# Work at the borders between the stages of an attention, linear attention and recurrence kernel is given another order

### Which function is being tuned?

```python
# layer 0: group norm, then attention over a 7x7 neighbourhood, 4 heads of 32 channels
x = x + _L0_conv_ref(_gn(x), w_qkv, b_qkv, rpb, w_proj, b_proj)
#   attn = softmax(q . k over the 49 neighbours + rpb bias); out = attn . v; out @ w_proj + b_proj
t = _to_tokens(x)                       # (2, 4096, 128)
# layer 1a: layer norm, then causal linear attention
t = t + _L1_attn_ref(_ln_t(t), attn_W, attn_b)
#   q, k = elu(q) + 1, elu(k) + 1
#   num = q . cumsum(k v^T); den = q . cumsum(k); num / den
# layer 1b: layer norm, product with W, batch norm, then a recurrence over all tokens
t = t + _L1_ffn_ref(_ln_t(t), ffn_W, ffn_V, gamma, beta)
#   y[t] = sigmoid(Wx[t] + y[t-1] @ V.T)
```

### Which lines change?

- Space for the probabilities is allotted ahead of the first stage, and half of the transposed x lies in it. The first stage shares its banks with the scores. Strips 0 and 1 are scored after the projections of groups 11 and 13, and biased and exponentiated within that stage (the second half of strip 1's exponentials remains behind it). GpSimd places keys and queries ahead of its last bias addition.
- GpSimd normalises groups 1, 2 and 3 of the linear attention. The second part of the norm has its root and its scales in step 0. VectorE combines queries and keys of group 0 ahead of the last strip's residual.
- The second norm's `AHEAD` goes from 4 to 6: groups 0 to 5 are normalised by ScalarE and GpSimd (two tiles each), and VectorE takes two tiles from group 6 on. It measures the first products ahead of the last statistics.

```diff
+            x_place = sb("x_place", [128, T])
+            PROBS = 4 * NH * KEYS
+            probs = x_place[:, 0:PROBS].rearrange("p (n g h k) -> p n g h k", n=2, g=2, h=NH)
+            negmax = x_place[:, PROBS:PROBS + 4 * NH].rearrange("p (n g h) -> p n g h", n=2, g=2)
...
+            ps_s = [pb(f"ps_s{i}", [128, 512]) for i in range(NH)]
+            scored = sem("scored")
...
+                ps_t, ps_g = ps_s[0:2], ps_s[2]
...
+                def x_cols(g):
+                    return (x_place, x_b)[g // GB][:, g % GB * G:(g % GB + 1) * G]
...
-                        pool.wait_ge(bias_built, 6)
-                        nc.gpsimd.tensor_tensor(bias_tab[:, :, :, 0].rearrange("p r c k -> p (r c) k"),
-                                                bias_tab[:, :, :, 0].rearrange("p r c k -> p (r c) k"),
-                                                toeplitz[:, 0:1].broadcast_to([128, 6, KEYS]), ALU.add)\
-                            .then_inc(bias_built, 1)
                         pool.wait_ge(k_border_set, 4 * B)
                         pool.wait_ge(q_out, 1)
                         for n in range(2):
                             place_keys(n)
                             place_queries(n)
+                        pool.wait_ge(bias_built, 6)
+                        nc.gpsimd.tensor_tensor(bias_tab[:, :, :, 0].rearrange("p r c k -> p (r c) k"),
+                                                bias_tab[:, :, :, 0].rearrange("p r c k -> p (r c) k"),
+                                                toeplitz[:, 0:1].broadcast_to([128, 6, KEYS]), ALU.add)\
+                            .then_inc(bias_built, 1)
...
+                            if g == NG - 5 or g == NG - 3:
+                                pe.wait_ge(weights1_ready, 1)
+                                pe.wait_ge(folded, B * FOLDS)
+                                score(pe, (g - NG + 5) // 2 - 1, (g - NG + 7) // 2 % 2)
...
+                            if NG - 4 <= g < NG - 1:
+                                exponential(act, (g - NG + 4) // 2, (g - NG + 4) % 2, range(NH))
...
+                            if g == NG - 5 or g == NG - 3:
+                                n = (g - NG + 5) // 2
+                                dve.wait_ge(bias_built, 7)
+                                dve.wait_ge(scored, n + 1)
+                                bias(n)
...
-            AHEAD = 4
+            AHEAD = 6
...
-                    for t in range(TG, 2 * TG):
-                        last = nc.gpsimd.tensor_scalar(z[:, 1, t - TG, :], res[:, t, :], ln_mean[:, t:t + 1],
-                                                       ln_rstd[:, t:t + 1], ALU.subtract, ALU.mult)
-                    last.then_inc(z_ready, 1)
+                    for g in range(1, POOL_GROUPS):
+                        if g >= 2:
+                            pool.wait_ge(z_turned, g - 1)
+                        for t in range(g * TG, (g + 1) * TG):
+                            last = nc.gpsimd.tensor_scalar(z[:, g % 2, t % TG, :], res[:, t, :], ln_mean[:, t:t + 1],
+                                                           ln_rstd[:, t:t + 1], ALU.subtract, ALU.mult)
+                        last.then_inc(z_ready, 1)
...
-                    for n in range(-1, 2):
-                        if n >= 1:
-                            turn_rest(n, n % 2)
-                        score(n, n % 2)
-                        if n >= 1:
-                            weigh(n, n % 2)
-                        if n >= 0:
-                            turn_main(n, n % 2)
+                    turn_main(0, 0)
+                    for n in range(1, 2):
+                        turn_rest(n, n % 2)
+                        score(pe, n, n % 2)
+                        weigh(n, n % 2)
+                        turn_main(n, n % 2)
...
-                        if isinstance(g, int) and g == 1:
+                        if is_first(g):
                             nc.scalar.preload_act_table(ACT.Sqrt)
                             layernorm_scalar(act, 0, 1)
                             nc.scalar.preload_act_table(ACT.Exp)
-                            act.wait_ge(ln_step[0], 2 * LN_STEPS)
+                        if isinstance(g, int) and g + 2 < POOL_GROUPS:
+                            return
                         if not is_last(g, 2):
                             normalise(g + 2, s)
                         elif not is_last(g):
                             nc.scalar.preload_act_table(ACT.Sqrt)
                             layernorm_scalar(act, 1, 0)
-                    steps(act, ahead, step)
+                    steps(act, ahead, step, lambda: act.wait_ge(ln_step[0], 2 * LN_STEPS))
...
-                    for n in range(STRIPS + 5):
-                        if n <= STRIPS:
+                    for n in range(STRIPS + 4):
+                        if 2 <= n <= STRIPS:
                             dve.wait_ge(scored, n + 1)
                         if n >= 5:
                             residual(n - 5)
-                        if n < STRIPS:
+                        if 2 <= n < STRIPS:
                             bias(n)
                         if 1 <= n <= STRIPS:
...
+                            dve.wait_ge(one_set, 1)
+                            dve.wait_ge(k_placed, STRIPS + 1)
+                            nc.vector.memset(kv[:, 1, TG, :], 0.0).then_inc(kv_zeroed, 1)
...
                         mask(g, s)
+                        if is_first(g):
+                            dve.wait_ge(measured, NT)
+                            layernorm_moments(dve, 0, 1)
...
                         sums(g, s)
                         if is_first(g):
-                            dve.wait_ge(measured, NT)
-                            layernorm_moments(dve, 0, 1)
-                        elif isinstance(g, int) and g == 1:
                             layernorm_scales(dve, 0, 1)
...
                         combine(0, 0)
+                        residual(STRIPS - 1)
                         values(0, 0)
+                        measure(STRIPS - 1)
+                        dve.wait_ge(kv_zeroed, 1)
...
                     outputs(NG - 1)
+                    product_statistics(0, 0)
+                    product_statistics(1, 1)
                     statistics(NG - 1)
+                    product_statistics(2, 0)
                     dve.wait_ge(stats_ready, NT)
                     layernorm_moments(dve, 1, 1)
-                    product_statistics(0, 0)
+                    normalise_tiles(nc.vector, AHEAD, V_TILES, zn_ready_v)
+                    product_statistics(3, 1)
                     layernorm_scales(dve, 1, 1)
-                    for g in range(NG):
-                        if AHEAD <= g + 2 < NG:
-                            normalise_tiles(nc.vector, g + 2, V_TILES, zn_ready_v)
-                        if g > 0:
-                            product_statistics(g, g % 2)
+                    for g in range(4, NG):
+                        if AHEAD < g + 3 < NG:
+                            normalise_tiles(nc.vector, g + 3, V_TILES, zn_ready_v)
+                        product_statistics(g, g % 2)
```

More of the change, by code:

```diff
@@ L208, in neighborhood_attention_linear_attention_rnn_kernel @@
             k_placed = sem("k_placed")
+            x_place = sb("x_place", [128, T])
+            PROBS = 4 * NH * KEYS
+            probs = x_place[:, 0:PROBS].rearrange("p (n g h k) -> p n g h k", n=2, g=2, h=NH)
+            negmax = x_place[:, PROBS:PROBS + 4 * NH].rearrange("p (n g h) -> p n g h", n=2, g=2)
+            pb = banks(whole)
+            ps_s = [pb(f"ps_s{i}", [128, 512]) for i in range(NH)]
+            scored = sem("scored")
+            biased = [sem(f"biased{i}") for i in range(2)]
@@ new lines, in neighborhood_attention_linear_attention_rnn_kernel, with score @@
+            exponentiated = [sem(f"exponentiated{g}") for g in range(2)]
+            BIASED = 8 * (1 + NH)
+            def score(pe, n, s):
+                pe.wait_ge(wp_in, 16)
+                wait(pe, biased[1], BIASED * (n + 1))
+                pe.wait_ge(k_placed, n + 2)
+                pe.wait_ge(q_placed, n + 2)
+                for g in range(2):
+                    for j in range(GBL):
+                        at = g * GBL + j
+                        for h in range(NH):
+                            hd = slice(h * HD, (h + 1) * HD)
+                            last = nc.tensor.matmul(
+                                ps_s[h][j * Q:(j + 1) * Q, g * KEYS:(g + 1) * KEYS],
+                                q_now[hd, 1 - s, at, :], k_now[hd, 1 - s, :, at * QC:at * QC + KC],
+                                start=True, stop=True, tile_position=(h * HD, j * Q))
+                last.then_inc(scored, 1)
@@ new lines, in bias @@
+            def bias(n):
+                r = n % SB
+                rows = 0 if r == 0 else 2 if r == SB - 1 else 1
+                for g in range(2):
+                    for h in range(NH):
```

(40 more changed lines are left out.)

### Where does the old version spend its time?

One profiled execution on the slowest core, in us unless ns is written; L12 is line 12 of the kernel. 1 busy time (PEld: TensorE's weight loads), 2 busy tenths in 40 slices (PEclk: granted clock), 3 DMA queues, 4 the chain that ended last, 5 costly groups with the idle time before them and its releaser, 6 DMA issues. The chain is left out here.

```text
span 422.4 us, 17480 instructions
## 1 busy us (share of the span) xinstructions
PE 386.8 (92%) x6813; PEld 318.1 (75%) x6813; DVE 284.5 (67%) x1290; ACT 287.3 (68%) x694; POOL 174.5 (41%) x282
## 2 busy tenths in 40 slices
PE   4899996789999999999866899999999879699996
PEld 3566665678889888888745788888888754399996
DVE  2833225579999999999857276768768987602334
ACT  3656556678888888888656667576776646467664
POOL 9594723445546555652322224334252655100000
PEclk9999998999999999999999899999999989989999
DMA  8986557655665756666000010100101065001224
GB/s 223 279 201 188 185 184 190 160 132 138 151 154 135 169 130 163 139 151 155 19 1 27 0 50 25 49 27 26 49 25 50 27 205 243 2 0 40 111 101 148
DMA packets 81090, 47.06 MB, mean 111 GB/s; under 512 B 22096, under 2 KB 76816, under 8 KB 80800
## 3 DMA queue, kind: packets, MB, share of 16 engines
q1 hardware_dynamic: 77952, 45.44, 39.2%
q0 software_dynamic: 1408, 0.71, 1.0%
q10 hardware_dynamic: 1696, 0.53, 0.6%
HBM read 29.34 MB, written 17.08 MB: 110 GB/s over the span
## 5 line engine op out<-in xcount | busy, mean ns | idle before, releaser
L1161 ACT ACTIVATE probs<-probs,negmax 128x140 f32<-128x140 f32 x256 | 84.0, 400 | 21.6 <-DVE negmax L1346 21.6
L1346 DVE CUSTOM_DVE_ANT_0 probs<-ps_s,bias_tab 128x140 f32<-128x140 f32 x256 | 59.5, 298 | 5.1 <-PE ps_s L945 5.1
L864 POOL TENSOR_SCALAR states<-states 128x512 f32<-128x512 f32 x15 | 22.4, 1495 | 79.1 <-ACT states L1216 79.1
L829 POOL COPY probs_rest<-probs 128x80 f32<-128x80 f32 x64 | 16.4, 256 | 63.6 <-ACT probs L1161 63.5
L945 PE MATMUL ps_s<-k_now,q_now 32*32 32x140 f32 x2112 | 37.6, 294 | 3.6 <-DVE negmax L1346 2.1
L968 PE MATMUL ps_o<-v_main,main_t 124*32 124x33 f32 x2048 | 31.1, 196 | 3.2 <-issue 3.2
L916 PE MATMUL ps_key<-ident,probs 128*124 128x128 f32 x256 | 34.0, 277 | 0.0
L968 PEld LDWEIGHTS ps_o<-v_main,main_t 124*32 124x32 f32 x2048 | 30.7, 110 | 3.5 <-issue 3.5
L945 PEld LDWEIGHTS ps_s<-k_now,q_now 32*32 32x32 f32 x2112 | 24.2, 104 | 11.7 <-issue 4.7
L916 PEld LDWEIGHTS ps_key<-ident,probs 128*124 128x124 f32 x256 | 29.3, 141 | 0.3 <-issue 0.2
L573 DVE TENSOR_TENSOR value_place<-ps_v,bv_n 128x512 f32<-128x512 f32 x16 | 11.1, 692 | 27.4 <-PE ps_v L421 27.4
(11 more groups left out here) (195 smaller groups left out, 1083.2 us busy)
## 6 DMA issues: line engine op xcount, KB each, us to landing
v_main<-v_windows SPq DMA_DIRECT2D x32, 528.0 KB
v_windows<-value_place SPq DMA_DIRECT2D x32, 132.0 KB
res<-in_x SPq DMA_DIRECT2D x16, 256.0 KB, 5.5
t_map<-res SPq DMA_DIRECT2D x16, 256.0 KB, 2.3
chunked<-t_map SPq DMA_DIRECT2D x2, 2048.0 KB, 9.4
out<-res SPq DMA_DIRECT2D x7, 512.0 KB, 2.7
v_windows<-value_place SPq DMA_DIRECT2D x32, 99.0 KB
v_rest<-v_windows SPq DMA_DIRECT2D x128, 16.5 KB
```

Source lines behind the costliest of these rows:

```text
L864: nc.gpsimd.tensor_scalar(expo[:, s, 0, :], expo[:, s, 0, :], 1.0, None, ALU.min)\
L1161: last = nc.scalar.activation(probs[:, n % 2, g, h, :], probs[:, n % 2, g, h, :], ACT.Exp, bias=negmax[:, n % 2, g, h:h + 1], scale=-1.0)
L1346: nc.vector.tensor_tensor_reduce(out=probs[:, n % 2, g, h, :], in0=ps_s[h][:, g * KEYS:(g + 1) * KEYS], in1=bias_tab[:, rows, g, h, :], sc ...
```

### How fast was the old version?

| | |
|---|---|
| time, median of 3 runs | 426.93 us (426.52 to 427.38) |
| time of the profiled execution | 424.24 us |
| span of the profiled execution | 422.4 us |
| busy over the span | PE 386.8 us (92%), VectorE 284.5 (67%), ScalarE 287.3 (68%), GpSimd 174.5 (41%) |
| last VectorE addition of the projections | begins at 64.16 us |
| strip 0 scored, exponentials begin | 65.32 us, 66.93 us |
| TensorE busy, 80 to 150 us (strips) | 67.81 of 70 us |
| TensorE busy, 60 to 70 us | 6.66 of 10 us |
| TensorE's granted clock, 70 to 80 us | 0.84 of full |
| ScalarE's normalising in four steps of the linear attention begins | 255.41, 262.67, 270.21, 277.47 us |
| VectorE's four tiles of group 15's result, and its statistics of them | 341.16 us (1.13), 342.32 us (0.87) |
| TensorE's turning of groups 6, 7, 8 for the products | 350.67, 352.13, 353.49 us |

### Did it help?

Run time went down by 3.6%.

The changed kernel takes 411.34 us (median of 4 runs, 410.62 to 412.07) against 426.96 us before (4 runs, 426.52 to 427.38): a ratio of 0.9636, 95% interval 0.9604 to 0.9669, or 15.6 us less. The two profiled executions lie closer together, 424.24 and 412.07 us, with spans of 422.4 and 410.3 us. The two spans differ by 12.1 us and not by 15.6.

A forecast was written before the change was run, and what follows sets the result against it. The prediction took TensorE to set the pace nearly everywhere, so gains come where it stands at a border. Terms 7.5 + 3.3 + 1.5 = 12.3 us turn 426.9 into 414.6 us, between 411.0 and 418.8.

The forecast's parts named there:

- the start of the linear attention: Where TensorE waits 5.24 us for group 3; GpSimd's normalising and VectorE's earlier combine were to save together 7.5 us.
- the first border: Projections' end to the third strip's scoring: scores moved into the projections were to save 1.5 us.
- the products: Turning of groups 3 and 4, 3.76 us apart against about 1.4 settled; six groups ahead were to save 3.3 us.
- VectorE combining group 0: Start of the linear attention: VectorE's combine at 213.38 can start near 212.0, 1.3 us sooner.
- the excess: Linear attention's start: two steps take 21.34 us, settled steps 7.35 each; the 6.6 us above that should vanish.
- two table loads give back 0.4 us: Linear attention's start: table loads of 1.28 us follow step 0's exponentials in place of 1.65 us normalising, losing some 0.4.
- The strongest way to slower: GpSimd's three groups take twice as long, delaying step 1 by 8 us; projections stretch 4 us net; end near 428 us.
- the value loads: First border: they start behind the longer projections, which may take most of the perhaps 1.7 us gained.

### Why was the prediction nearly right, and where it missed?

The forecast was 414.6 us and faster, with a range down to 411.0; it is 411.34, near that end. Its sum, 12.3 us, meets the profiled pair (12.1 us by span), and falls 3.3 us short of the medians (15.6 us). That it meets the pair is partly luck: the three changed stretches gave 8.07, 4.51 and 1.06 us there, 13.6 together, and the profiled execution of the changed kernel had lost 2.11 us in its first projections, before the change acts.

**The main cause is the start of the linear attention.** With that part of the change undone alone the kernel took 421.17 us, 9.8 more than changed; undoing the first border took 414.55 and undoing the products 414.84, 3.2 and 3.5 more. In the trace TensorE no longer stands 5.24 us for group 3 of that stage, and from turning group 0 to turning group 4 it needs 28.07 us for 36.14. The prediction had put 7.5 us on it, and the pair shows 8.07: 1.64 from VectorE combining group 0 ahead of the last strip's residual (1.3 were forecast), and 6.43 between the first products of queries and keys and those of group 3 (28.34 us before, 21.91 after, and three times the 7.28 us from group 3's turning to group 4's are 21.8). The forecast that the excess vanishes held. The forecast that two table loads give back 0.4 us missed: from the first product to that of group 1 it took 6.87 us, before 7.02, because GpSimd had group 2 ready by then; TensorE's product of group 1 began at 221.09 us, when GpSimd's addition had ended, behind a wait of 1.37 us.

**Why TensorE stood there.** The prediction said that ScalarE can't normalise group 3 before the second root. That was half of it. ScalarE also waited 2.72 us for scales that only groups 13 to 15 need, as its row in the timeline of the kernel before shows:

```profile
232.21 1.65 ACT L1202 ACTIVATE states<-res,ln_diff,ln_rstd 128x128 f32<-128x128 f32 x4 [2.72 <-DVE ln_diff L168]
```

In the kernel before, with that wait alone moved behind group 7, TensorE stood 2.54 us for 5.24, and the time was 423.71 us beside 427.92. The other part is real work ahead of group 3: two table loads of 1.28 us, a root of 0.21 and 1.65 of normalising. Taking the root one step earlier doesn't remove it, it moves it: with GpSimd on one group only and all else as changed, TensorE stood 4.45 us for group 2, and the kernel took 416.47 us. From the first products to those of group 3 that was 26.01 us, no better than the 25.49 with the wait alone moved. GpSimd's normalising is what takes ScalarE's work off the path; whether it would have done so with the root left in step 1 no run shows.

**The strongest way to slower didn't come.** It was that GpSimd takes twice as long beside a busy VectorE. Its twelve tiles took 9.99 us, 0.83 each against 0.785 before (3.14 for four).

**The products were mis-sized, 3.3 us for 4.51.** The gap between the turning of groups 3 and 4 for the products went from 3.76 to 1.35 us as forecast; TensorE had stood in it for 1.81 us because VectorE measured the first products late, and for 0.23 us for the normalised tiles. What the term left out is what follows such a wait: in the kernel before 6 us with a granted clock of 0.72 and 0.71, in the changed one 1.00. With the products' order put back alone, the same gap came without that fall, and the stage took 25.51 us: 2.95 us are the order's, 1.56 the clock's. The early measuring and the six groups ahead were undone together, so what each is worth is not shown.

**The first border came to about what was forecast, 1.5 us, by the traces.** From the first projection to the settled strips four traces with scores inside the projections have a mean of 66.65 us, three without 67.99, so 1.3 us, and part of that is clock: two of the three had more of half clock than the others, and the third has 67.25. The runs with this part undone lay 3.2 us higher. The third strip's scores did come sooner, by some 2.1 us once a late start of this execution's projections is taken off, and the value loads took part of it back, as the prediction had feared: TensorE then stood 3.04 us for strip 0's values and ran at a clock of 0.56 for the next stretch. With the value loads of strips 0 and 1 both issued ahead of the two stores that otherwise stand between and behind them the kernel took 413.35 us, no better.

**The missing 3.4 us.** Before and after differ by 15.6 us by medians and by 12.2 us in the profiled executions (424.24 and 412.07). All 18 timed runs of the kernel before lie between 425.74 and 429.07 us, so its profiled 424.24 is an uncommonly short execution, and 412.07 is the slowest of the changed kernel's four. A sum of durations from one execution inherits its luck. Two things were seen to vary: the first projection starts between 20.6 and 21.7 us, and half-clock stretches of some 3 us come or stay away in the same code, each worth about 1.5 us. As far as the traces tell, the start accounts for most: group 11's projection, ahead of all that the change does to TensorE, begins at 50.91 us in the profiled kernel before and at 53.02 in the changed one, the latest of eight traces (the others 50.90 to 52.24), which is 2.11 of the 3.4 us. The clock bears on the rest: over the whole execution it was 0.983 in the profiled kernel before and 0.963 to 0.980 in its 14 runs beside the experiments, but 0.992 in the slow profiled execution of the changed kernel and 0.986 or 0.987 in its three faster ones. So the clock alone doesn't order the times, and how the rest divides stays open.

### What carries over to other kernels?

At a border between two stages look for waits that are wider than the data asks for: one wait for scales of late groups held an early group by 2.7 us. Moving a root with its table loads one step earlier did not pay while the same engine had the next group to normalise behind it: the stand moved with it, until an idle engine took that work. Price a wait of TensorE with the half-clock stretch that may follow it, here about 1.5 us each, and take the spread of several executions rather than one profile as the base of a sum.

### What did the runs show of the hardware?

**The clock falls behind a wait in one execution and not in another.** Behind the gap of 3.76 or 3.77 us at the products the granted clock fell in two traces (0.72 and 0.50 in the windows from 345 us, the kernel before and that with one wait moved) and stayed at 1.00 in a third. The changed kernel's start of the linear attention ran alike in four traces but for this: to group 3's first product 21.91 and 21.89 us without a fall, 23.54 and 23.52 with one. The windows of the kernel with the products put back:

```profile
219.00:222.00 3.00, 1.77 (x13) 1.61 (x14) 2.79 (x9) 2.26 (x4) 0.75 (x1) 0.96 0.01 3
222.00:225.00 3.00, 3.00 (x5) 1.25 (x5) 0.21 (x1) 1.74 (x3) 0.00 (x0) 0.50 0.02 5
```

Here waits of 0.85 and 1.36 us had gone before, and 3 us at 1.2 GHz followed; in the changed kernel's trace the same waits (0.87 and 1.37 us) brought no fall; each such stretch cost 1.5 to 1.6 us. The Trainium skill, in "TensorE: Matmul & The Clock Gate", section "HAM oscillation — how this bites in real kernels", says that work behind a wait for data can start at half clock. The trace agrees at the start of the linear attention, where eight products behind the wait of 5.24 us took 1.91 us for 1.06.

**VectorE beside GpSimd.** VectorE's combining of group 0's queries reads two operands from SBUF. It took 0.93 to 0.95 us in the four traces where GpSimd was normalising at that moment, and 0.68 or 0.69 in the four where GpSimd had only one group and had ended. This is the timeline row of the changed kernel with one group for GpSimd:

```profile
211.59 0.68 DVE L1543 SCALAR_TENSOR_TENSOR states<-states 128x512 f32<-128x512 f32 x1
```

By the Trainium skill, "SBUF — State Buffer", section "🔬 SBUF: two separate sides", the two share a pair of ports, and of a VectorE operation with two inputs from SBUF and a GpSimd operation that reads SBUF the one that starts later waits until the other has ended. These rows agree, with 0.25 us. But VectorE's next operation, the combining of the keys, has two inputs from SBUF too and took 0.68 us beside the same GpSimd work (at 213.39 us in the changed kernel), so not every such operation was held up, and why is open.
